# A fill behind 33 instead of 10 row stores, and two larger powers in place of three

## The chip, the cores and the metric

The kernel runs on one core of a Trainium2 chip. The metric is the device time of one launch in microseconds. One launch computes a whole transformer layer on 4 sequences of 1024 tokens with 128 features each, 4096 tokens in all. The engines are TensorE (PE), VectorE (DVE), ScalarE (ACT), GpSimd (POOL) and SyncE (SP), which here only issues transfers.

## The reference, cut to what matters

```python
x = layernorm(x + attention(x))            # linear attention, 16 heads of 8, 32 features per head
x = layernorm(x + experts(x))              # over the last axis, eps 1e-5

def experts(x):
    scores = x @ wr + br                   # 8 experts
    expert_id = argmax(scores, axis=-1)    # one expert per token
    h = gelu(x @ w1[e] + b1[e])            # 128 -> 512, exact gelu, for each expert e
    y = h @ w2[e] + b2[e]                  # 512 -> 128
    return y[expert_id]

def layernorm(x):
    return (x - mean(x)) / sqrt(var(x) + 1e-5)
```

Everything is float32.

## The kernel before, in words

The first half (about 140 us) computes the attention in 8 groups of 512 tokens and scatters the rows, sorted by expert, to a table `sorted_rows` in HBM. With each row goes its token number.

The second half is the part that the change touches. The sorted rows are cut in 39 tiles of 128 rows (`NT` = 39, tiles 0 to 38). Each tile belongs to one expert. For a tile:

- SP loads the tile's rows (`load_rows`, L423) and the expert's first weights (`load_weights`, L428).
- PE turns the rows (`turn`, L818), multiplies by the first weights (`up`, L825) and by the second (`down`, L838). The PE runs step s as turn(s + 2), up(s + 1), down(s).
- ACT copies the turned rows (L991) and applies gelu (L1001).
- DVE adds the product to the row (`add_row`, L1331), adds the bias of the next tile (`add_bias`, L1325), takes mean and variance (`row_statistics` L1335, `row_moments` L1339) and, some steps later, normalises the row in place (`normalise_tile`, L1376: subtract the mean, multiply by 1/sqrt(var + eps)). Step s of DVE is headed by `add_row(s)`.
- POOL stores the tile's rows to their places in the output with an indirect transfer (`store`, L580). `out_dram` is the output; the rows of tiles 0 to 12 lie in `xs`, those of tiles 13 to 38 in `x_all`.

Behind a store stands, for some tiles, a fill: `keep_apart` (L575) sets a scratch tile `apart` of 128 x 408 words to zero. Nothing reads it. The same fill stands between some of the scatters of the first half. A fill waits for the fill before it, and for nothing else.

The factor 1/sqrt(var + eps) comes in three ways. For tiles 6 to 28 DVE works it out itself with Newton steps (`root`, L1347 on; tables `ROOTS` and `ROOT_FROM`). For the tiles of `BATCHES`, POOL raises var + eps to the power -0.5 for all tiles of a batch in one instruction (`inverse_deviations`, L569); DVE forms var + eps for it once the last tile of the batch has its variance (`add_row_epsilon`, L1345, tile `ve`). For tiles 37 and 38 ACT works it out.

Each engine runs its instructions strictly in the order written. POOL's order in this half is: for each tile t, the power that `POWER_BEFORE` puts ahead of it, then store(t), then the fill if there is one. DVE's order is set by `NORMALISED_IN`, which names for each step the tiles that are normalised at its end. The last batch is normalised outside of that table: its first tile behind `add_row(37)`, the others behind the variance of tile 37. The kernel ends when all 39 stores have landed (SP's wait on `stored`, L461).

Rows without a token carry a number past the last token, and the store drops them.

Of the kernel before, what the change touches and what calls it, by code (L numbers as in the profile page):

```python
# [33 lines left out]
def build(nc, x, w_qkv, proj, w_out, b_out, wr, br, w1, b1, w2, b2, out):  # L34
    B, N, D = x.shape
    H, HD, F = proj.shape
    E, _, FF = w1.shape
    T = B * N // P
    TB = N // P
# [19 lines left out]
    with ctx:  # L59
# [290 lines left out]
        def rank_slots(g):  # L350
# [7 lines left out]
        GA, GB = 4, 6  # L358
        NA, NB = [-((E * (P - 1) - g * GT * P) // P) for g in (GA, GB)]
        assert NA < XS < NB < NT and (NT - XS) * RW <= T * D and (NB - XS) * RW <= 2 * GT * D  # L360
        BATCHES = [range(0, 6), range(29, 32), range(32, 34), range(34, 37)]
        ROOTS = [range(t, t + 4) for t in range(6, 26, 4)] + [range(26, 29)]
        ROOT_OF = {t: n for n, tiles in enumerate(ROOTS) for t in tiles}
        ROOT_STEPS = 12
        ROOT_FROM = {tiles[-1] + 1 + i: (n, 4 * i) for n, tiles in enumerate(ROOTS) for i in range(ROOT_STEPS // 4)}
        ALONE = BATCHES[-1][-1] + 1
        assert ALONE == NT - 2
        LAST_OF = {tiles[-1]: j for j, tiles in enumerate(BATCHES)}
        BATCH_OF = {t: j for j, tiles in enumerate(BATCHES) for t in tiles}
        LAST_ROWS = len(BATCHES[-1])  # L370
        MOST_ROWS = max(len(tiles) for tiles in BATCHES)
        NORMALISED_IN = {s: (s - 6,) for s in range(6, 28)}
        NORMALISED_IN |= {28: (22, 23), 29: (24,), 30: (25,), 31: (26,), 32: (27, 28), 33: (29, 30), 34: (31,), 35: (32, 33)}
        POWER_BEFORE = {27: 1, 30: 2, 34: 3}
        assert MOST_ROWS <= 6
        assert sorted(t for tiles in NORMALISED_IN.values() for t in tiles) == list(range(ALONE - LAST_ROWS))
        assert all(BATCHES[BATCH_OF[t]][-1] <= s if t in BATCH_OF else ROOTS[ROOT_OF[t]][-1] + 3 <= s
                   for s, tiles in NORMALISED_IN.items() for t in tiles)


        def row_slot(t):

            return xs[:, t, :] if t < XS else xs_more[:, t - XS, :]
# [81 lines left out]
        def _(pool):  # L465
# [100 lines left out]
            def inverse_deviations(j):  # L566
                at = slice(BATCHES[j][0], BATCHES[j][-1] + 1)
                pool.wait_ge(ve3_ready, j + 1)
                g_.tensor_tensor(rstd3[:, at], ve3[:, at], minus_half[:, 0:len(BATCHES[j])], ALU.pow).then_inc(rstd3_ready, 1)  # L569
# [3 lines left out]
            def keep_apart():  # L573
                reach(pool, apart_set, kept[0])
                g_.memset(apart[:, :], 0.0).then_inc(apart_set, 1)  # L575
                kept[0] += 1

            def store(t):
                pool.wait_ge(y_ready, t + 1)
                g_.indirect_dma_start(out=out_rows, out_offset=bass.IndirectOffsetOnAxis(ap=row_slot(t)[:, D:D + 1].bitcast(I32), axis=0),  # L580
                                      in_=row_slot(t)[:, 0:D], in_offset=None, bounds_check=last_token,
                                      oob_is_err=False).then_inc(stored, 16)
                if t < 10:
                    keep_apart()

            def pair_sum(u):
# [29 lines left out]
            for t in range(NT):  # L616
                if t in POWER_BEFORE:
                    inverse_deviations(POWER_BEFORE[t])
                store(t)
# [425 lines left out]
        def _(dve):  # L1045
# [281 lines left out]
            def add_row(t):  # L1327
                row = row_slot(t)[:, 0:D]
                dve.wait_ge(xb3_ready, t + 1)
                dve.wait_ge(y_pre, t + 1)  # L1330
                v.tensor_tensor(row, y_bank[t % 4][:, 0:D], row, ALU.add).then_inc(yx_ready, 1)  # L1331

            def row_statistics(t):
                dve.wait_ge(yx_ready, t + 1)
                v.bn_stats(stats3[:, :], row_slot(t)[:, 0:D]).then_inc(stats3_ready, 1)  # L1335
# [34 lines left out]
            def normalise_tile(t):  # L1370
                row = row_slot(t)[:, 0:D]
                if t in ROOT_OF:
                    dve.wait_ge(guess_step, ROOT_STEPS * (ROOT_OF[t] + 1))
                else:
                    dve.wait_ge(rstd3_ready, BATCH_OF[t] + 1)
                v.tensor_scalar(row, row, mv3[:, t, 0:1], rstd3[:, t:t + 1], ALU.subtract, ALU.mult).then_inc(y_ready, 1)  # L1376
# [262 lines left out]
            last = BATCHES[-1]  # L1639
# [4 lines left out]
            row_moments(NT - 2)  # L1644
            normalise_tile(last[1])
            normalise_tile(last[2])
            add_row(NT - 1)
            row_statistics(NT - 1)
            row_moments(NT - 1)
# [36 lines left out]
```

## Time and profile before

| what | value |
|---|---|
| device time, median of 3 runs | 212.07 us (211.93 to 212.42) |
| the profiled execution's own time | 212.14 us |
| its span in the profile | 210.4 us |
| granted TensorE clock over the span | 0.984 of full speed |
| PE busy | 192.7 us, 92% |
| DVE busy | 162.3 us, 77% |
| ACT busy | 145.8 us, 69% |
| POOL busy | 128.6 us, 61% |
| start of the first store (tile 0) | 148.44 us |
| start of the last store (tile 38) | 207.84 us |

The span runs from the first to the last record. 1.7 us of the device time lie outside of it. Every time of an event is counted from the start of the span. In a timeline row the first number is the start, the second the duration, and the brackets give how long the engine stood idle before it and what ended that ("issue" means that the profile shows nothing that it waited for).

### The profile page before, as it was taken

What the parts mean: (1) busy time and instruction counts of PE and PEld (TensorE: products, weight loads), DVE (VectorE), ACT (ScalarE), POOL (GpSimd) and SP (SyncE); (2) the same over time, 40 slices, a digit from 0 to 9 for tenths busy, and PEclk for the clock granted to TensorE, in tenths of its full rate; (3) what the DMA queues carried; (4) which work ended last, traced back from release to release, by engine and by line L of the source; (5) the groups of instructions that cost most, each with busy time, mean ns of one, the idle gap of its engine ahead of it and who ended that gap; (6) DMA issues with size and microseconds to landing.
All of it is one profiled execution on the core that took longest, in us unless ns stands there. A gap on an engine that the chain in (4) does not pass through costs nothing.

```text
span 210.4 us, 6070 instructions
## 1 busy us (share of the span) xinstructions
PE 192.7 (92%) x1691; PEld 153.0 (73%) x1698; DVE 162.3 (77%) x628; ACT 145.8 (69%) x379; POOL 128.6 (61%) x175
## 2 busy tenths in 40 slices
PE   7998999999999999999998898979999999999910
PEld 2687888888776455655462398969999999998910
DVE  1467788687675699999999967878998876786651
ACT  3387888887766768778875567877677666766650
POOL 8523244251459510666774669789998775468875
PEclk9999999999999999999999999999999999999985
DMA  4799999999999000011013766487788688782010
GB/s 107 204 362 415 402 403 396 398 393 401 358 294 249 1 0 3 15 39 51 26 40 90 215 180 209 140 201 210 221 213 240 182 212 242 200 228 78 29 37 7
DMA packets 28417, 40.46 MB, mean 192 GB/s; under 512 B 3497, under 2 KB 18126, under 8 KB 28384
## 3 DMA queue, kind: packets, MB, share of 16 engines
q1 hardware_dynamic: 26112, 35.80, 54.9%
q0 software_dynamic: 2272, 4.27, 5.8%
q8 instruction: 15, 0.25, 0.5%
q14 instruction: 18, 0.15, 0.2%
HBM read 17.95 MB, written 22.56 MB: 193 GB/s over the span
## 4 chain that ended last, share of the span: by engine, by line
PE 62%; DVE 12%; issue 8%; DMA 7%; POOL 3%; SPq 3%; ACT 3%; DVEq 0%; ACTq 0%
PE pair L319 18%; PE pair L825 13%; PE pair L838 9%; PE bank L672 6%; DMA xs<-sorted_rows 3%; PE bank L838 3%; POOL out_dram L580 3%; DMA x_all<-sorted_rows 2%; PE pair L818 2%; PE pair L642 2%; PE bank L652 2%; DVE qfeat L1118 2%; PE bank L752 1%; SPq L311 1%; SPq L428 1%
## 5 line engine op out<-in xcount | busy, mean ns | idle before, releaser
L1001 ACT ACTIVATE qfeat<-pair,w_sb 128x128 f32<-128x128 f32 x156 | 44.7, 368 | 21.3 <-PE pair L825 19.8
L825 PE MATMUL pair<-xsT,w_slot 128*128 128x128 f32 x312 | 41.6, 277 | 0.5
L552 POOL DMA_INDIRECT sorted_rows<-x,dest x32 | 32.2, 1007 | 13.3 <-DVE dest L1229 6.4
L825 PEld LDWEIGHTS pair<-xsT,w_slot 128*128 128x128 f32 x312 | 37.8, 192 | 1.5 <-issue 1.5
L319 PE MATMUL pair<-wkv_part,xT_all 128*128 128x256 f32 x192 | 34.1, 321 | 1.6 <-ACT vals L924 0.8
L591 POOL TENSOR_TENSOR ksum<-kfeat 128x512 f32<-128x512 f32 x12 | 16.3, 1355 | 31.3 <-DVE kfeat L1089 31.3
L580 POOL DMA_INDIRECT out_dram<-x_all x26 | 25.7, 989 | 12.5 <-DVE x_all L1376 9.0
L319 PEld LDWEIGHTS pair<-wkv_part,xT_all 128*128 128x128 f32 x192 | 28.5, 188 | 5.0 <-issue 5.0
L838 PE MATMUL pair<-w_sb,qfeat 128*128 x232 | 30.8, 276 | 0.6 <-DVE res L1146 0.6
L838 PEld LDWEIGHTS pair<-w_sb,qfeat 128*128 128x128 f32 x232 | 28.2, 192 | 0.9 <-issue 0.9
L319 PE MATMUL pair<-xT_all,wq_part 128*128 128x512 f32 x72 | 24.2, 456 | 0.0
L937 ACT ACTIVATE qexp<-pair,minus_one 128x512 f32<-128x512 f32 x24 | 16.5, 689 | 8.4 <-PE pair L319 8.4
L1089 DVE SCALAR_TENSOR_TENSOR kfeat<-pair,qexp 128x512 f32<-128x512 f32 x16 | 11.0, 690 | 10.4 <-ACT vals L924 6.7
L1118 DVE SCALAR_TENSOR_TENSOR qfeat<-pair,qexp 128x512 f32<-128x512 f32 x24 | 16.3, 681 | 2.5 <-ACT qexp L937 2.4
L533 POOL TENSOR_TENSOR rstd<-var_eps,minus_half 128x4 f32<-128x4 f32 x8 | 8.4, 1054 | 15.9 <-DVE var_eps L1165 15.8
L319 PEld LDWEIGHTS pair<-xT_all,wq_part 128*128 128x128 f32 x72 | 13.9, 193 | 1.6
L914 ACT ACTIVATE qexp<-pair,zero 128x512 f32<-128x512 f32 x16 | 11.0, 690 | 5.0 <-PE pair L319 3.8
L580 POOL DMA_INDIRECT out_dram<-xs x13 | 12.8, 984 | 2.4 <-issue 2.4
L970 ACT ACTIVATE x<-res,shift,rstd 128x128 f32<-128x128 f32 x32 | 14.0, 489 | 0.1
L991 ACT COPY xsT<-pair 128x128 f32<-128x128 f32 x39 | 10.9, 278 | 3.8 <-PE pair L818 3.7
L1080 DVE TENSOR_SCALAR qexp<-qexp 128x512 f32<-128x512 f32 x16 | 11.6, 722 | 1.6 <-ACT qexp L918 1.1
L672 PE MATMUL bank<-kfeat,vals 128*32 128x128 f32 x256 | 12.5, 278 | 0.0
(203 smaller groups left out, 409.4 us busy)
## 6 DMA issues: line engine op xcount, KB each, us to landing
sorted_rows<-pad_rows SPq DMA_DIRECT2D x11, 1584.0 KB, 21.3
w_slot<-in_L_ffn_w_dram SPq DMA_DIRECT2D x39, 256.0 KB, 3.4
x_all<-in_L_attn_x_dram SPq DMA_DIRECT2D x8, 256.0 KB, 5.5
w_sb<-in_L_ffn_w_dram SPq DMA_DIRECT2D x4, 512.0 KB, 13.9
x_all<-sorted_rows SPq DMA_DIRECT2D x26, 66.0 KB, 2.6
xs<-sorted_rows SPq DMA_DIRECT2D x13, 66.0 KB, 2.6
w_sb<-in_L_ffn_b_dram SPq DMA_DIRECT2D x1, 512.0 KB, 7.7
sorted_rows<-x,dest POOLq DMA_INDIRECT x32, 2.8
```

Of the source, the lines that this page charges most:

```text
L319: last = nc.tensor.matmul(out[:, to], weights[:, w, :], moving[:, m, of], start=(start and w + m == 0), stop=(w == 1))
L552: g_.indirect_dma_start(out=sorted_rows, out_offset=bass.IndirectOffsetOnAxis(ap=dest[:, ring, i:i + 1], axis=0), in_=x1[:, ring, i, :], i ...
L580: g_.indirect_dma_start(out=out_rows, out_offset=bass.IndirectOffsetOnAxis(ap=row_slot(t)[:, D:D + 1].bitcast(I32), axis=0), in_=row_slot( ...
L591: g_.tensor_tensor(ksum[:, n % 2, :], kfeat[:, at, :], kfeat[:, at + 1, :], ALU.add).then_inc(ksum_ready, 1)
L672: last = mm(kv_bank[heads, a * P:(a + 1) * P], weights(heads), feats[:, k * P:(k + 1) * P], start=start, stop=stop, skip_group_check=True)
L825: last = mm(h_bank[t % 2][:, k * P:(k + 1) * P], w1_slot[:, t % WB, k * P:(k + 1) * P], xsT[:, t % 2, :], start=True, stop=True)
L838: last = mm(y_bank[t % 4][:, 0:D], hT[:, t % 2, k * P:(k + 1) * P], w2_sb[:, bass.ds(w_at[t] + k * D, D)], start=(k == 0), stop=(k == FC - 1))
L937: a_.activation(qexp[:, (n + 2) % QB, :], q_bank[n % QB][:, :], ACT.Exp, bias=minus_one[:, :]).then_inc(q_exp, 1)
L970: a_.activation(x1[:, g % XR, i, 0:D], res[:, par, i, :], ACT.Identity, bias=shift[:, par, i:i + 1], scale=rstd[:, par, i:i + 1]).then_inc ...
L1001: a_.activation(hT[:, t % 2, k * P:(k + 1) * P], h_bank[t % 2][:, k * P:(k + 1) * P], ACT.Gelu, bias=w2_sb[:, bass.ds(w_at[t] + (FF + D + ...
L1080: v.tensor_scalar(kexp[:, t % 3, :], kexp[:, t % 3, :], 1.0, None, ALU.min).then_inc(k_min, 1)
L1118: v.scalar_tensor_tensor(qfeat[:, g % 2, k, :], q_bank[n % QB][:, :], 1.0, qexp[:, (n + 2) % QB, :], ALU.max, ALU.min).then_inc(q_done, 1)
```

## The change

Four places are edited.

```diff
@@ tables of the second half
-        BATCHES = [range(0, 6), range(29, 32), range(32, 34), range(34, 37)]
+        BATCHES = [range(0, 6), range(29, 33), range(33, 37)]
...
-        NORMALISED_IN |= {28: (22, 23), 29: (24,), 30: (25,), 31: (26,), 32: (27, 28), 33: (29, 30), 34: (31,), 35: (32, 33)}
-        POWER_BEFORE = {27: 1, 30: 2, 34: 3}
+        NORMALISED_IN |= {28: (22,), 29: (23,), 30: (24,), 31: (25, 26), 32: (27,), 33: (28,), 34: (29, 30), 35: (31,), 36: (32,)}
+        POWER_BEFORE = {27: 1, 33: 2}
@@ store(t), GpSimd
-                if t < 10:
+                if t < 33:
                     keep_apart()
@@ end of the vector engine's program
             normalise_tile(last[1])
             normalise_tile(last[2])
+            normalise_tile(last[3])
             add_row(NT - 1)
```

There are 23 more fills, behind the stores of tiles 10 to 32. The powers for 29 to 31, 32 to 33 and 34 to 36 become two, for 29 to 32 and 33 to 36. The first still stands before store 27; the second and last now stands before store 33, where the last stood before store 34. Several normalisations move by a step.

POOL from store 27 on, before. `rstd` is the tile with the factors, `ve` the one with var + eps; the row of 128x3 words is a power for three tiles:

```order
L580 DMA out_dram<-x_all 4096x128 x14
L569 TENSOR_TENSOR rstd<-ve,minus_half 128x3
L580 DMA out_dram<-x_all 4096x128 x3
L569 TENSOR_TENSOR rstd<-ve,minus_half 128x2
L580 DMA out_dram<-x_all 4096x128 x4
L569 TENSOR_TENSOR rstd<-ve,minus_half 128x3
L580 DMA out_dram<-x_all 4096x128 x5
```

POOL from the fill behind store 30 on, in the changed kernel:

```order
L575 MEMSET apart 128x408
L580 DMA out_dram<-x_all 4096x128
L575 MEMSET apart 128x408
L580 DMA out_dram<-x_all 4096x128
L575 MEMSET apart 128x408
L569 TENSOR_TENSOR rstd<-ve,minus_half 128x4
L580 DMA out_dram<-x_all 4096x128 x6
```

Behind the last power there stood five stores, now six; ahead of it there is now a fill behind every store.

DVE at the end of step 31 and in step 32, as a difference. `mv` holds mean and variance, L1376 is a normalisation, L1345 forms var + eps of a batch:

```order
-L1345 TENSOR_SCALAR ve<-mv 128x3
-L1376 TENSOR_SCALAR x_all<-x_all,mv,rstd 128x128
-L311 TENSOR_LOAD w_tab
-L1331 TENSOR_TENSOR x_all<-pair,x_all 128x128
-L1325 ISA
-L1325 TENSOR_TENSOR x_all<-x_all,w_sb 128x128
-L1335 BN_STATS stats<-x_all 128x6
-L1339 BN_AGGR mv<-stats 128x2
 L1376 TENSOR_SCALAR x_all<-x_all,mv,rstd 128x128 x2
 L311 TENSOR_LOAD w_tab
+L1331 TENSOR_TENSOR x_all<-pair,x_all 128x128
```

Step 31 ended with the var + eps of tiles 29 to 31 and one normalisation (tile 26). It now ends with two (tiles 25 and 26), and the var + eps comes in step 32, for four tiles.

## Rows read from the trace of the kernel before

**Rows 1.** The page: busy time, share of the span and instructions of each engine.

```profile
PE 192.7 (92%) x1691; PEld 153.0 (73%) x1698; DVE 162.3 (77%) x628; ACT 145.8 (69%) x379; POOL 128.6 (61%) x175
```

**Rows 2.** The chain that ended last, two pieces: start, us, what.

```profile
184.50 5.20 DMA x_all<-sorted_rows
...
197.50 0.99 POOL out_dram L580
```

**Rows 3.** POOL's timeline: start, us, instruction, idle before it.

```profile
148.44 1.00 POOL L580 DMA_INDIRECT out_dram<-xs  x1 [0.16 <-issue]
...
150.06 0.99 POOL L580 DMA_INDIRECT out_dram<-xs  x1 [0.17 <-issue]
...
164.47 0.98 POOL L580 DMA_INDIRECT out_dram<-xs  x1 [0.17 <-issue]
165.76 0.98 POOL L580 DMA_INDIRECT out_dram<-xs  x1 [0.30 <-issue]
...
183.72 0.98 POOL L580 DMA_INDIRECT out_dram<-x_all  x1 [1.04 <-DVE x_all L1376]
...
189.42 0.98 POOL L580 DMA_INDIRECT out_dram<-x_all  x1 [0.84 <-DVE x_all L1376]
...
191.50 1.04 POOL L580 DMA_INDIRECT out_dram<-x_all  x1 [0.19 <-issue]
...
200.08 0.98 POOL L580 DMA_INDIRECT out_dram<-x_all  x1 [0.31 <-issue]
201.05 0.91 POOL L569 TENSOR_TENSOR rstd<-ve,minus_half 128x3 f32<-128x3 f32 x1
202.64 1.04 POOL L580 DMA_INDIRECT out_dram<-x_all  x1 [0.67 <-DVE x_all L1376]
203.98 0.99 POOL L580 DMA_INDIRECT out_dram<-x_all  x1 [0.30 <-issue]
...
207.84 0.98 POOL L580 DMA_INDIRECT out_dram<-x_all  x1 [0.30 <-issue]
```

**Rows 4.** POOL's waits, 164 to 204 us: total, times, longest.

```profile
POOL out_dram L580 <- DVE x_all L1376: 9.0, 14, 1.2
```

**Rows 5.** The fills: shortest, median and longest in ns, first and last start.

```profile
L575 POOL MEMSET apart<- x20: 452/465/484, 127.2 to 163.8; 128x408 f32 x20
```

**Rows 6.** DVE's timeline, step 28 to the end.

```profile
183.09 0.60 DVE L1376 TENSOR_SCALAR x_all<-x_all,mv,rstd 128x128 f32<-128x128 f32 x2
...
185.01 0.34 DVE L1376 TENSOR_SCALAR x_all<-x_all,mv,rstd 128x128 f32<-128x128 f32 x1
...
186.76 0.56 DVE L1376 TENSOR_SCALAR x_all<-x_all,mv,rstd 128x128 f32<-128x128 f32 x1
...
188.81 0.34 DVE L1376 TENSOR_SCALAR x_all<-x_all,mv,rstd 128x128 f32<-128x128 f32 x1
...
192.33 0.29 DVE L1331 TENSOR_TENSOR x_all<-bank,x_all 128x128 f32<-128x128 f32 x1 [1.31 <-PE bank L838]
...
198.96 0.17 DVE L1345 TENSOR_SCALAR ve<-mv 128x3 f32<-128x3 f32 x1
...
202.00 0.35 DVE L1376 TENSOR_SCALAR x_all<-x_all,mv,rstd 128x128 f32<-128x128 f32 x1 [1.91 <-POOL rstd L569]
...
205.50 0.35 DVE L1637 TENSOR_SCALAR x_all<-x_all,mv,rstd 128x128 f32<-128x128 f32 x1
```

**Rows 7.** POOL's powers for four tiles in the first half, ns.

```profile
L533 POOL TENSOR_TENSOR rstd<-var_eps,minus_half x8: 1020/1041/1165, 78.2 to 132.1; 128x4 f32<-128x4 f32 x8
```

**Rows 8.** The normalisations, ns, 148 to 164 us (fills) and 165 to 190 us.

```profile
L1376 DVE TENSOR_SCALAR xs<-xs,mv,rstd x9: 315/726/917, 148.4 to 161.6; 128x128 f32<-128x128 f32 x9
L1376 DVE TENSOR_SCALAR x_all<-x_all,mv,rstd x14: 314/343/564, 165.9 to 188.8; 128x128 f32<-128x128 f32 x14
```

**Rows 9.** TensorE's weight loads, at 177.9 us.

```profile
177.90 0.97 PEld L825 LDWEIGHTS pair<-xsT,w_slot 128*128 128x128 f32 x8 [0.28 <-issue]
```

**Rows 10.** DVE's waits for PE, 165 to 190 us: total, times, longest.

```profile
DVE x_all L1331 <- PE pair L838: 5.0, 10, 0.8
```

## The prediction

> **What bounds the kernel now.** I read the busy shares first. PE is busy for 92% of the span and POOL for 61% [rows 1], which would make POOL's work look free. But a share is a mean over the whole span, and the change touches only the last 60 us, so the chain that ended last comes next. It runs over PE until about 196 us and is on POOL's stores from 197.50 [rows 2] to the end. POOL's timeline then shows why [rows 3]. The first store starts at 148.44, late against PE, which has done many tiles by then. POOL works off this backlog, overtakes, and then waits for DVE's normalisations: 14 waits, 9.0 us in all [rows 4]. After store 26 (189.42) it is again without slack, because a power costs it about a store's time, and the last six stores follow each other with nothing between them but POOL's own spacing. The kernel ends with store 38 at 207.84 plus 1.6 us to the end of the span.
>
> So the question is how POOL's own sequence of 39 stores grows, and how much of the growth falls into its waits for DVE.
>
> **The spacing of stores.** With a fill behind each, stores 0 to 10 start from 148.44 to 164.47: 16.03 / 10 = 1.603 us. Without, stores 10 and 11 start at 164.47 and 165.76: 1.29 us (the last three gaps, 203.98 to 207.84, give 1.287) [rows 3]. A fill takes 0.465 us [rows 5], but the idle gap ahead of the next store shrinks from 0.30 to 0.17 us, so a fill costs 0.32 us. 23 fills are 7.3 us of POOL. They are worth this only where POOL does not wait.
>
> **Stores 10 to 26.** From 164.47, stores go at 1.603 us. Store 22 would start at 164.47 + 12 x 1.603 = 183.71. In the trace it starts at 183.72, released by a normalisation (183.09, the first of the two) that stays where it is, in step 28 [rows 3, 6]. So the twelve fills behind tiles 10 to 21 just eat the waits and cost nothing that lasts. Now the moved normalisations count. Tile 23 goes from step 28 to 29, tile 24 from 29 to 30, tile 25 from 30 to 31, into the places at 185.01, 186.76 and 188.81. A store starts 0.27 us after its normalisation ends (188.81 + 0.34 = 189.15, store at 189.42). Store 23: 185.01 + 0.34 + 0.27 = 185.62 (POOL alone would be ready at 185.32). Store 24: 186.76 + 0.56 + 0.27 = 187.59 (POOL: 187.22). Store 25: 189.42 (POOL: 189.19). Store 26 then follows at POOL's spacing, 191.02, where it started at 189.42. So 1.60 us are lost here, of which the moved step of tile 25 is the cause as much as the fills: POOL alone, never waiting, would have store 26 at 164.47 + 16 x 1.603 = 190.12.
>
> **Stores 27 to 32, with the first power.** Store 26 takes 0.98 and its fill 0.47, and with a handover of 0.02 the power starts at 192.49. Its input is there: tile 32's variance belongs to step 32, and step 33 began at 192.33 [rows 6]. Four tiles take 1.04 us (the median of eight powers of that shape [rows 7]), until 193.53. Store 27 starts 0.19 later, as after the old power (191.50 [rows 3]), at 193.72. That store takes 1.04 instead of 0.98, so store 28 is at 195.38, and four gaps of 1.603 bring store 32 to 201.79. Its row is normalised by about 199.4, behind the var + eps of tile 36 at 198.96, so nothing waits for DVE here.
>
> **The end.** 201.79 + 0.98 + 0.47 + 0.02 = 203.26 starts the last power, until 204.30. In the trace the last power began at 201.05, ended at 201.96, DVE's normalisation of the batch's first tile started at 202.00, and its store at 202.64, 0.68 after the power's end [rows 3, 6]. The same wait is now in front of store 33: 204.98. Then 1.34 to the next (202.64 to 203.98) and four gaps of 1.287: store 38 at 211.47, against 207.84. Six stores stand behind this wait instead of five. DVE is blocked until 204.30 too, but its chain to the last tile has room: tile 38's row was normalised at 205.50 + 0.35 = 205.85 [rows 6], 3.9 after the old power's end, and one more normalisation (about 0.3) makes it 208.5, against a store at 211.47.
>
> Sum so far: +3.63 us.
>
> **What the fills do to DVE.** The normalisations take 726 ns (median of 9) while fills run and 343 ns (median of 14) afterwards [rows 8]. An instruction of DVE is held while a fill is under way. This reaches the path only where POOL waits for DVE, which is tiles 23 to 25, and only the last counts. The fill behind store 24 runs from 188.57 to 189.04 and covers the start of tile 25's normalisation (188.81) by 0.23 us. The other bounds are 0 (the shortest of the nine took 315 ns) and 0.38 (the difference of the medians). I take 0.23: total +3.86.
>
> The Trainium skill (page "SBUF — State Buffer", section "SBUF: two separate sides") says that DVE and GpSimd share one pair of ports as an exclusive lock, and that whichever starts first keeps it for the whole instruction while the other is fully blocked. By that rule the wait is the rest of the running fill, 0.23 here; by the medians alone it would be 0.38 and the sum 0.15 longer. The trace agrees with a block in kind, but its longest, 917 ns, is 0.57 over the undisturbed median and more than one whole fill.
>
> **Elsewhere.** The order of PE, ACT and SP is untouched. DVE has slack while it waits for PE: 5.0 us in 10 waits on one of its tiles [rows 10], 0.5 us per wait, and the fills would take 0.38 of it per tile. If this cover went, every tile would slip. The transfer that PE waited for around 184.50 took 5.20 us [rows 2], and PE stood still for about 0.8 us (DVE's wait of 1.31 at 192.33 against its usual 0.5). An earlier delay of 0.28 is at 177.90 [rows 9]. Both may come out differently under other spacings of the stores. Only the earlier one is ahead of tile 25's normalisation, so at most 0.3 us hang on it.
>
> The profiled execution took 212.14 us, 1.7 more than its span: 212.14 + 3.86 = 216.0. It is 0.07 above the median of the runs, so the forecast is 215.9.
>
> **Bounds.** Low: POOL never waits for DVE, -0.90 and -0.23, which is +2.73 and 214.8. High: 0.38 in place of 0.23 (+0.15), an idle gap of 0.17 before each power as before a store (+0.30), the longest power of 1.165 twice (+0.25): +4.56 and 216.6.
>
> **The rivals.**
>
> (a) *POOL alone sets it.* Tiles 23 to 25 are ready in time because PE and DVE run earlier. For it speaks that 0.28 us of delay at 177.90 may go; against it that PE's steady steps give no more, which gets only to +3.3. Its end is 214.8, with what lies between at 215.4.
>
> (b) *DVE falls behind.* The fills take more than its 0.5 us of slack per tile, adds of rows slip, PE has to wait for its banks. For it: a median of +0.38 per tile in the normalisation alone, with other instructions on top. Against it: in the chain of waits PE hands over to PE alone between 150 and 164 us, where the fills already run. At 0.08 us a tile over 16 tiles it costs 1.3: 217.3.
>
> (c) *The fills are hidden and only the powers cost.* Then store 32 waits for its row, normalised at about 199.1 to 199.4 in step 36, and starts at 199.7. Power from 200.7 to 201.7, store 33 at 202.4, store 38 at 208.9: +1.05, 213.2. Against it stands the steady 1.603.
>
> (d) *Not slower.* The fills cost nothing, and spreading the stores also removes both of PE's delays (0.28 and 0.8 us). Everything in (c) then starts 1.1 earlier, store 38 at 207.8, and the time is 212.1. The place is the row load at 184.50, and it would decide only if stores with fills were spaced at 1.29 or less. Nothing in the trace shows that.
>
> **How the numbers follow.** The forecast has 0.73, (a) with all between 214.8 and 215.4 0.13, (b) 0.08, (c) 0.04, (d) 0.02. The range is 214.9 to 216.7: it holds the forecast with its bounds and most of (a). A change under 0.2% (0.4 us) could not be told from none. Faster 0.01, same 0.02, slower 0.97.
>
> **What would show it.** Right: 43 fills; stores from 10 to 22 at 1.60 us without waits for DVE; store 26 near 191.0 to 191.3; one power near 192.5 and one near 203.4, each about 1.04; store 38 near 211.5 to 211.9. Wrong: waits for DVE between stores 10 and 22, or the last power earlier than 202.5, or PE's last product later than in the trace of before by more than a few tenths.

## The result and the profile after

The changed kernel takes 215.64 us in the median of 10 runs (213.52 to 217.16), the kernel before 211.71 us in the median of 10 runs beside it. The ratio is 1.016, 95% interval 1.012 to 1.020. The medians are over all runs and the ratios leave out the runs of a slower state (here those over 1.5% above the fastest), so the ratio is a little smaller than that of the medians. In a second measurement the ratio was 1.018 (1.012 to 1.024). By the two ratios the change costs 3.4 and 3.8 us, by the medians 3.9 and 3.4, and the forecast was 3.8.

The page of the changed kernel, its span and the busy times, against [rows 1]:

```profile
span 215.7 us, 6091 instructions
...
PE 193.1 (90%) x1691; PEld 153.2 (71%) x1698; DVE 164.7 (76%) x627; ACT 145.4 (67%) x379; POOL 138.5 (64%) x197
```

PE has done the same work in the same number of instructions. POOL has 22 instructions more (23 fills, one power less) and is busy 9.9 us longer. That is still only 64% of the span, and nothing in these shares says that the kernel got slower by way of POOL.

This trace comes from the longest execution of the kernel (217.41 us); its first store is at 148.59 and store 26 at 192.78. Part of that is not the change. PE's turns of a tile, one in each step, in the timeline of the changed kernel (start, us, instruction):

```profile
152.81 0.33 PE L818 MATMUL pair<-ident,x_all 128*128 128x128 f32 x1
155.16 0.33 PE L818 MATMUL pair<-ident,x_all 128*128 128x128 f32 x1
157.48 0.27 PE L818 MATMUL pair<-ident,x_all 128*128 128x128 f32 x1
```

An undisturbed step is 1.90 us. Here are 2.35 and 2.32. Summed over the steps, this execution lost 2.0 us so, most of it between 152 and 162 us, where the kernel before has the same fills. I summed the same excess in the other traces: 1.2 us before (at 177 and 187 to 192), 2.0 here, and in the experiments below 1.4 (e1), 0.6 (e2), 0 (e3), 0.7 (e4), 0 (e5), 0.7 (e6), 0.8 (e7), 0.9 (a2), 1.3 (e8) and 1.2 (e9). Five of them (e2, e7, a2, e8, e9) have it behind the turns of tiles 18 and 19, the others elsewhere or nowhere, with fills and without. A second trace of the same changed kernel has 0.9 where the first has 2.0, so the size belongs to the execution more than to the kernel. The trace to compare with is therefore the second one (a2 below). The clock explains none of the difference: the granted clock is 1.00 in every stretch up to 198 us, before and in both traces of the changed kernel, and falls only behind that, where PE has little left to do (means of 0.76 before, 0.73 and 0.63).

The POOL timeline of that second trace:

```profile
148.08 1.00 POOL L580 DMA_INDIRECT out_dram<-xs  x1 [0.17 <-issue]
...
183.51 0.99 POOL L580 DMA_INDIRECT out_dram<-x_all  x1 [0.16 <-issue]
...
185.71 0.98 POOL L580 DMA_INDIRECT out_dram<-x_all  x1 [0.76 <-DVE x_all L1376]
...
189.16 0.98 POOL L580 DMA_INDIRECT out_dram<-x_all  x1 [0.36 <-DVE x_all L1376]
...
190.76 0.98 POOL L580 DMA_INDIRECT out_dram<-x_all  x1 [0.17 <-DVE x_all L1376]
...
192.13 1.07 POOL L569 TENSOR_TENSOR rstd<-ve,minus_half 128x4 f32<-128x4 f32 x1
...
201.52 0.98 POOL L580 DMA_INDIRECT out_dram<-x_all  x1 [0.17 <-issue]
...
202.88 1.06 POOL L569 TENSOR_TENSOR rstd<-ve,minus_half 128x4 f32<-128x4 f32 x1
204.62 1.04 POOL L580 DMA_INDIRECT out_dram<-x_all  x1 [0.67 <-DVE x_all L1376]
205.96 0.99 POOL L580 DMA_INDIRECT out_dram<-x_all  x1 [0.30 <-DVE x_all L1376]
...
211.13 0.98 POOL L580 DMA_INDIRECT out_dram<-x_all  x1 [0.30 <-issue]
```

These are stores 0, 22, 23, 25 and 26, the first power, store 32, the second power, and stores 33, 34 and 38. Counted from store 0, which takes out the different start of the two executions:

| event | forecast | second trace of after | before [rows 3] |
|---|---|---|---|
| store 22 | 35.27 | 35.43 | 35.28 |
| store 23 | 37.18 | 37.63 | 36.56 |
| store 25 | 40.98 | 41.08 | 39.16 |
| store 26 | 42.58 | 42.68 | 40.98 |
| first power | 44.05 | 44.05 | 41.97 |
| store 32 | 53.35 | 53.44 | 50.35 |
| last power | 54.82 | 54.80 | 52.61 |
| store 38 | 63.03 | 63.05 | 59.40 |

(The forecast column is without the 0.23 us that were added for DVE. The column of before holds two events, stores 25 and 32, that are not among the rows shown and come from the same view, and the store 23 of 185.00 and the power of 190.41.)

Three lines of the same trace's waits, from 140 us to the end (total, times, longest):

```profile
DVE x_all L1376 <- POOL rstd L569: 5.3, 1, 5.3
...
DVE x_all L1331 <- PE pair L838: 4.4, 10, 0.8
...
POOL out_dram L580 <- DVE x_all L1376: 3.1, 10, 0.8
```

POOL waits for DVE 3.1 us where it waited 9.0 in the same stretch (all of them are the 9.0 of [rows 4]). The single wait of 5.3 us is DVE at the end, blocked by the late last power; it was 1.91 us [rows 6]. At the end the roles have changed: DVE and PE are ready, POOL is late. DVE has not become idler on the way there. In this stretch it waits for PE 4.4 us on the banks `pair` and 1.9 on `bank`, against 6.9 and 2.8 before; in the window of [rows 10] the line reads 2.6 us in 6 waits, against 5.0 in 10.

**A second scale.** The table counts from store 0, and PE stands differently against store 0 in each execution. Where DVE's normalisations release the stores, PE is the better origin. These are PE's turns of tile 33 (the one in step 31) in the traces of before, of e2 below, and of a2:

```profile
185.47 0.27 PE L818 MATMUL pair<-ident,x_all 128*128 128x128 f32 x1
...
184.31 0.27 PE L818 MATMUL pair<-ident,x_all 128*128 128x128 f32 x1
...
184.99 0.27 PE L818 MATMUL pair<-ident,x_all 128*128 128x128 f32 x1
```

Counted from this turn, the traces of one kernel agree to 0.03 us from store 25 on, whatever PE lost in them (the changed kernel has store 25 at 4.20 and 4.17, store 38 at 26.11 and 26.14). The numbers of the experiments on this scale stand together behind the last of them.

### The profile page after: what moved, and what is told of

It reads as the page before. It is cut to its first block, busy times and chain, and to the rows that moved or that the text cites. A ratio compares the mean times of both kernels' runs of the same rounds, so it can differ in the third digit from the quotient of the medians.

```text
span 215.7 us, 6091 instructions
## 1 busy us (share of the span) xinstructions
PE 193.1 (90%) x1691; PEld 153.2 (71%) x1698; DVE 164.7 (76%) x627; ACT 145.4 (67%) x379; POOL 138.5 (64%) x197
## 4 chain that ended last, share of the span: by engine, by line
PE 65%; DVE 12%; issue 8%; DMA 4%; POOL 4%; SPq 3%; ACT 3%; DVEq 0%; ACTq 0%
PE pair L319 17%; PE pair L825 15%; PE pair L838 10%; PE bank L672 6%; DMA xs<-sorted_rows 3%; PE bank L838 3%; POOL out_dram L580 3%; PE pair L818 2%; PE bank L652 2%; DVE qfeat L1118 2%; PE pair L642 2%; PE bank L752 1%; SPq L428 1%; SPq L311 1%; PE pair L775 1%
## 5 line engine op out<-in xcount | busy, mean ns | idle before, releaser
L575 POOL MEMSET apart<- 128x408 f32 x43 | 20.2, 469 | 0.0
L1376 DVE TENSOR_SCALAR x_all<-x_all,mv,rstd 128x128 f32<-128x128 f32 x24 | 10.8, 489 | 5.4 <-POOL rstd L569 5.3
```

## The experiments

The theory is that of the prediction: the end is set by POOL's own sequence of stores. A fill costs 0.32 us where POOL does not wait and nothing where it does; the moved normalisations and the last power with six stores behind it make the rest. Each ratio below is against the kernel before, timed on the same chip.

**e1: the fills alone.** The kernel before with

```diff
-                if t < 10:
+                if t < 33:
```

> The kernel before with fills behind stores 0 to 32 and the old powers and normalisations. Theory (POOL's own sequence sets the end, a fill costs 0.32 us wherever POOL does not wait): stores run at 1.60 us from 148.4, store 26 near 190.1, the three powers still there, store 38 near 211.0 in the trace against 207.8, so +3.2 us over the kernel before. Rival (the powers and the moved normalisations make most of the loss): below +1.5 us. Rival (the fills are hidden in POOL's waits): within 0.4 us of before.

Measured: 215.45 us against 211.80 us, ratio 1.018 (1.015 to 1.022), that is 3.8 us of 211.8. From its POOL timeline, store 0, store 26, the first power, store 27, and store 38:

```profile
147.85 1.00 POOL L580 DMA_INDIRECT out_dram<-xs  x1 [0.17 <-issue]
...
190.52 0.98 POOL L580 DMA_INDIRECT out_dram<-x_all  x1 [0.17 <-issue]
191.90 0.97 POOL L569 TENSOR_TENSOR rstd<-ve,minus_half 128x3 f32<-128x3 f32 x1
193.07 1.10 POOL L580 DMA_INDIRECT out_dram<-x_all  x1 [0.20 <-issue]
...
211.45 0.98 POOL L580 DMA_INDIRECT out_dram<-x_all  x1 [0.30 <-issue]
```

The fills alone cost as much as the whole change, within the intervals; the expected 3.2 us lie inside this one (3.1 to 4.7). From store 26 to store 38 there are 20.93 us, where the steps of the prediction with the old powers give 20.9. From store 0 to 26 there are 42.67 where it has 41.68. The other 1.0 comes with PE's delays of 1.4 us in this trace: store 22 waited for its normalisation (0.36 us idle), and behind it the stores follow each other at 1.60. The rivals (under 1.5 us, hidden) fall.

**e2: the powers and moved normalisations alone.** The changed kernel with

```diff
-                if t < 33:
+                if t < 10:
```

> The changed kernel with fills behind stores 0 to 9 only, so the powers, the batches and the moved normalisations alone. Theory: store 32 waits for its own normalisation in step 36, store 33 must wait for the last power and six stores follow it: store 38 about 1.0 us later than before, +1.0 us. Rival (fewer powers save POOL one instruction of 0.8 us, nothing else counts): -0.8 to 0 us. The two parts do not add up: 3.2 and 1.0 alone, 3.6 together, since both use up the same slack of POOL.

Measured: 212.59 us, ratio 1.0042 (1.0015 to 1.0069), which is 0.9 us. Store 26, stores 32 and 33 with the power between them, and store 38:

```profile
189.39 0.98 POOL L580 DMA_INDIRECT out_dram<-x_all  x1 [0.30 <-issue]
...
198.12 0.98 POOL L580 DMA_INDIRECT out_dram<-x_all  x1 [0.30 <-issue]
199.09 1.07 POOL L569 TENSOR_TENSOR rstd<-ve,minus_half 128x4 f32<-128x4 f32 x1
200.83 1.04 POOL L580 DMA_INDIRECT out_dram<-x_all  x1 [0.67 <-DVE x_all L1376]
...
207.33 0.98 POOL L580 DMA_INDIRECT out_dram<-x_all  x1 [0.30 <-issue]
```

The size is what was expected, the mechanism is not. The expectation put the loss at the end: store 32 held by its normalisation, and six stores behind the power. But store 32 followed store 31 at POOL's spacing (0.30 us idle), and although six stores stand behind the power and its 0.67 us of wait, the whole stretch from store 26 (189.39 here) to store 38 is 17.94 us, against 18.42 before (207.84 - 189.42). With one power fewer the end is 0.48 us shorter. The loss lies ahead of store 26. Counted from PE's turn of tile 33, store 26 comes at 5.08 us here and came at 3.95 before (189.42 - 185.47): tile 25 is normalised one step later, and store 26 has to follow store 25. That is 1.13 later and 0.48 shorter, 0.65 us in all, inside the interval of the times (0.3 to 1.5).

0.9 and 3.8 alone are 4.7 against the 3.4 to 3.8 of both together. The sum is not clear of the intervals, but the direction is the one that a shared slack gives, and the scale of PE's turn gives it too: 0.65 and 3.40 alone, 3.75 together.

**e3: the fills up to store 21.** The changed kernel with `t < 22`.

> The changed kernel with fills behind stores 0 to 21. Theory: the twelve fills behind 10 to 21 only eat POOL's waits for DVE, so the time is that of the powers alone (+1.0 us), and the eleven behind 22 to 32 make the rest. Rival (every fill costs its 0.32 us): about +3.9 us less 11 x 0.32 = 3.5, so +0.4, or 12 x 0.32 = 3.8 over the powers alone. Rival (the fills delay VectorE's normalisations and through them everything): between, +1.5 to +2.5 us.

Measured: 212.36 us, ratio 1.0047 (1.0015 to 1.0079), the same as e2. Stores 0, 22, 26 and 38:

```profile
148.16 1.00 POOL L580 DMA_INDIRECT out_dram<-xs  x1 [0.16 <-issue]
...
183.47 0.98 POOL L580 DMA_INDIRECT out_dram<-x_all  x1 [0.17 <-issue]
...
189.40 0.98 POOL L580 DMA_INDIRECT out_dram<-x_all  x1 [0.30 <-issue]
...
207.33 0.98 POOL L580 DMA_INDIRECT out_dram<-x_all  x1 [0.31 <-issue]
```

Store 22 comes 35.31 us after store 0, against 35.28 before: twelve more fills, 3.8 us of POOL's time, and no delay. From store 25 on it is e2 to a few hundredths of a microsecond, counted from PE's turn. This is the clearest of the runs. The twelve fills behind 10 to 21 cost nothing and the eleven behind 22 to 32 carry the loss. That the twelve are free rests on what comes behind them. In this execution PE ran without a delay, and against PE's turn store 22 comes 0.9 us later than before, with no wait ahead of it (0.17 us idle). The waits ahead of stores 23 to 25 (0.33, 0.48 and 0.88 us idle), which the moved normalisations leave there, make it good. The run also tells against a loss by way of DVE from these twelve fills: its normalisations between 165 and 190 us took 456 ns in the median here against 340 in e2, and the time is the same.

**e4: tiles 23 to 26 normalised as early as before.** The changed kernel with

```diff
-        NORMALISED_IN |= {28: (22,), 29: (23,), 30: (24,), 31: (25, 26), 32: (27,), 33: (28,), 34: (29, 30), 35: (31,), 36: (32,)}
+        NORMALISED_IN |= {28: (22, 23), 29: (24,), 30: (25,), 31: (26,), 32: (27,), 33: (28,), 34: (29, 30), 35: (31,), 36: (32,)}
```

> The changed kernel, but tiles 23 to 26 normalised in the steps of before (28, 29, 30, 31), all else as changed. Theory: POOL does not wait for tiles 23 to 25 any more, store 26 at 190.1 in place of 191.0, and the whole kernel ends about 0.9 us earlier than the changed one, +2.7 us over before. Rival (these waits are not on the path, or the fills set DVE back anyway): same time as the changed kernel.

Measured: 214.56 us, ratio 1.0136 (1.0098 to 1.0174), 2.9 us. Stores 0, 26 and 38:

```profile
147.98 1.00 POOL L580 DMA_INDIRECT out_dram<-xs  x1 [0.17 <-issue]
...
190.03 0.99 POOL L580 DMA_INDIRECT out_dram<-x_all  x1 [0.17 <-issue]
...
210.47 0.98 POOL L580 DMA_INDIRECT out_dram<-x_all  x1 [0.30 <-issue]
```

Store 26 comes 42.05 us after store 0, 0.63 earlier than in the second trace of the changed kernel, and store 38 62.49 after it, 0.56 earlier. The two executions differ in PE's delays (0.7 and 0.9 us), so the scale of PE's turn is the fairer one: 0.80 us earlier at store 26 and 0.73 at store 38. The sign is the theory's, the size four fifths of the 0.9. The timed ratios differ by 0.25 to 0.45%, inside their intervals, so in the times the effect is not shown; the traces show it with one execution each.

**e5: the added fills made small.** The changed kernel with fills of 16 words behind stores 10 to 32:

```diff
-                    keep_apart()
+                    keep_apart(408 if t < 10 else 16)
...
-                g_.memset(apart[:, :], 0.0).then_inc(apart_set, 1)
+                g_.memset(apart[:, 0:words], 0.0).then_inc(apart_set, 1)
```

> The changed kernel with the 23 added fills cut from 128 x 408 to 128 x 16 words; the first ten stay. Theory (what counts is POOL's time): a fill this small fits into the 0.30 us that stand between two stores anyway, stores go at 1.29 to 1.4 us, and the time is that of the powers alone, +0.8 to +1.3 us over before. Rival (any instruction between two stores costs the same handover, or stores are slowed by the waits on the fills' own semaphore): +3 us or more, as the changed kernel.

Measured: 212.41 us, ratio 1.0040 (1.0006 to 1.0075). Two stores with a small fill between them:

```profile
165.93 0.98 POOL L580 DMA_INDIRECT out_dram<-xs  x1 [0.18 <-issue]
166.90 0.14 POOL L575 MEMSET apart<- 128x16 f32 x1
167.22 0.98 POOL L580 DMA_INDIRECT out_dram<-xs  x1 [0.18 <-issue]
```

The spacing is 1.29 us with the fill as without. 0.14 us of fill and 0.18 of handover fill just the 0.30 us that stand between two stores anyway. Between two stores it is the duration of the fill that costs, not one more instruction or its semaphore. Ahead of a power it is not shown to be free: from store 26 to store 38 it is 18.18 us, against 17.94 in e2, with 0.14 of it in a longer first power (1.21 us). e2, e3 and e5 agree to 0.07%, and what they share is the powers and the moved normalisations.

**e6: the last power one store earlier.** If the end is a chain of POOL with a wait behind the last power, the kernel before can be made faster by giving POOL something to do in that wait:

```diff
-        POWER_BEFORE = {27: 1, 30: 2, 34: 3}
+        POWER_BEFORE = {27: 1, 30: 2, 33: 3}
```

> The kernel before with its last power (tiles 34 to 36) ahead of store 33 instead of store 34; nothing else moved. Theory (the end is a chain of POOL: last power, 0.68 us of wait for DVE, stores): the power's input is there at about 199.1, store 33 now fills the 0.68 us in which POOL waited, and the kernel is 0.4 to 0.5 us faster than before. Rival (the order of the last power does not matter, the landing of the last stores or PE sets the end): within 0.2 us of before. Rival (store 33 is pushed back and the tail with it): +0.8 us.

Measured: 210.78 us, ratio 0.9972 (0.9937 to 1.0008). Stores 32, the power, and stores 33 and 34:

```profile
198.96 0.98 POOL L580 DMA_INDIRECT out_dram<-x_all  x1 [0.30 <-issue]
199.93 0.92 POOL L569 TENSOR_TENSOR rstd<-ve,minus_half 128x3 f32<-128x3 f32 x1
201.03 1.04 POOL L580 DMA_INDIRECT out_dram<-x_all  x1 [0.18 <-issue]
202.37 0.99 POOL L580 DMA_INDIRECT out_dram<-x_all  x1 [0.30 <-DVE x_all L1376]
```

From store 32 to store 34 it is 3.41 us. Before it was 3.85: 1.29 from store 32 to store 33, and 202.64 - 200.08 = 2.56 from there to store 34 [rows 3]. The 0.44 us are what was expected. The time alone, with an interval that holds 1, did not decide.

**e7: no fills behind stores.** The kernel before with `t < 0`.

> The kernel before without any fill behind a store (those between the scatters stay). Theory: POOL overtakes PE about four tiles earlier and then waits for DVE instead, so the end is the same, within 0.4 us of before. Rival (fills cost their time everywhere): 10 x 0.32 = 3.2 us faster. Rival (fills keep the stores out of the way of the row and weight loads): slower than before by 0.5 us or more, with PE waiting longer for loads between 148 and 165 us.

Measured: 211.45 us, ratio 1.0008 (0.9972 to 1.0045). Stores 10 and 12:

```profile
161.03 0.98 POOL L580 DMA_INDIRECT out_dram<-xs  x1 [0.30 <-issue]
...
164.03 0.98 POOL L580 DMA_INDIRECT out_dram<-xs  x1 [0.73 <-DVE xs L1376]
```

POOL reaches store 10 three microseconds earlier (12.94 us after store 0, which is at 148.09, against 16.03) and by store 12 waits for DVE. The end is the same: 22.36 us from PE's turn of tile 33 to store 38, against 22.37 before. No help from the fills to the loads can be seen either. What ten fills do or spare here is within -0.3% and +0.45%.

**a2: the changed kernel again.** This is the second trace above.

> The changed kernel once more, on the chip of the runs beside it. Theory: about +3.4 to +3.9 us over before. Its trace shows whether the 1.7 us that PE lost before tile 26 in the first trace belong to the change (then store 26 is near 192.8 again) or to that execution (then it is near 191.0).

Measured: 215.21 us against 211.81 us, ratio 1.018 (1.012 to 1.024). Store 26 is at 190.76, so the 1.7 us belonged to the first execution.

**e8 and e9: the early power, twice more.** e8 is e6 with `t < 0` for the fills, e9 is e6 again.

> The kernel before with its last power ahead of store 33 and without any fill behind a store. Theory: the fills behind stores change nothing, the early power gives its 0.4 to 0.5 us, so 0.2 to 0.25% faster than before, the same as with the early power alone. Rival (the early power gives nothing): ratio 1.000.

> The early power alone once more, on the chip of the run beside it: theory 0.2 to 0.25% faster than before; the first time it was 0.28% with an interval that held 1.0.

Measured: e8 210.98 us against 211.46, ratio 0.9967 (0.9939 to 0.9994); e9 211.36 us, ratio 0.9978 (0.9949 to 1.0007). Three measurements give 0.9972, 0.9967 and 0.9978. Only e8's interval excludes 1. All three lie where 0.44 us put them (0.9979) or a little lower. The traces are clearer: from store 26 to store 38 it is 17.91 us in e6, e8 and e9 alike, and 18.42 in the two kernels with the power ahead of store 34 (before and e7). I take the early power as a small gain of 0.2 to 0.3%, shown by the traces and supported by the times. It is the one change here that is likely better than both kernels.

**All runs on the scale of PE's turn of tile 33** (us; the last two columns are store 38 against before by one trace each, and what the timed runs say with their interval):

| run | store 26 | from store 26 to 38 | store 38 | against before | timed |
|---|---|---|---|---|---|
| before | 3.95 | 18.42 | 22.37 | | |
| e7, no fills | 3.94 | 18.42 | 22.36 | 0.0 | +0.2 (-0.6 to 1.0) |
| e6, e8, e9, early power | 3.95 | 17.91 | 21.86 | -0.5 | -0.6, -0.7, -0.5 (each within 0.6 to 0.8 either way) |
| e2, powers and moved normalisations | 5.08 | 17.94 | 23.02 | +0.65 | +0.9 (0.3 to 1.5) |
| e3, with fills to 21 | 5.09 | 17.93 | 23.02 | +0.65 | +1.0 (0.3 to 1.7) |
| e5, with small fills | 5.09 | 18.18 | 23.27 | +0.9 | +0.8 (0.1 to 1.6) |
| e1, fills alone | 4.84 | 20.93 | 25.77 | +3.4 | +3.8 (3.1 to 4.7) |
| e4, changed, tile 25 earlier | 4.97 | 20.44 | 25.41 | +3.0 | +2.9 (2.1 to 3.7) |
| changed, first trace | 5.79 | 20.32 | 26.11 | +3.7 | +3.4 (2.5 to 4.3) |
| changed, second trace (a2) | 5.77 | 20.37 | 26.14 | +3.8 | +3.8 (2.6 to 5.1) |

Of the 3.75 us of the change, 1.8 lie ahead of store 26 and 1.9 behind it. e1 and e4 have fills behind the same stores, and e4, with two powers in place of three, needs 0.5 us less from store 26 on. No run has the larger powers with every normalisation in its old step, so what they would gain alone is not measured in time; 0.5 us is an estimate from these two traces and from 17.94 against 18.42 in e2 and before.

## Why the prediction was right, point by point

**The spacing.** 1.603 us with a fill and 1.29 without held (ten stores with fills took 16.02 to 16.14 us in all traces that have them), and e5 showed that the 0.32 us are the fill's duration less what fits in the gap.

**Stores 10 to 26.** The step "the twelve fills behind tiles 10 to 21 just eat the waits and cost nothing that lasts" was tested by e3 and holds for this kernel. Store 26 was forecast 42.58 us after store 0 and came at 42.68. That closeness is in part luck: the forecast took over how PE stood against store 0 in one execution, and e1, where nothing moved tile 25, has 42.67 in a trace in which PE lost more. Counted from PE's turn, the forecast has store 26 at 3.95 + 1.60 = 5.55, or 5.78 with the 0.23 us for DVE, and it came at 5.77. The share of tile 25's later normalisation (0.9) is 0.8 by e4.

**The powers and the end.** From store 26 to store 38 the forecast has 20.45 us, and the two traces of the changed kernel have 20.37 and 20.32. Inside, two errors cancel in part: the power behind a fill starts 1.37 us after its store and not 1.47, and it takes 1.06 to 1.07 and not 1.04. (The prediction's "last six stores" that follow each other before are five, 34 to 38, as it counts them later.) The wait of 0.68 ahead of store 33 was met (0.67 idle), as was "six stores stand behind this wait instead of five". But those six stores are not a loss of the power change: with the same fills the old powers take 20.93 us (e1), half a microsecond more.

**What the fills do to DVE.** This term (0.23 us) was mis-sized; it came out at 0.37, and a term of -0.15 that the sum does not have cancelled the excess. Without fills around it (e3) the two normalisations of step 31 start at 187.49, 3.18 us after PE's turn, and store 25 at 188.11. In the second trace of the changed kernel they start at 188.21, 3.22 us after it, and store 25 at 189.16, so 4.17 after PE's turn and not 3.80. The fill behind store 24 runs from 188.33 to 188.80:

```profile
187.49 0.60 DVE L1376 TENSOR_SCALAR x_all<-x_all,mv,rstd 128x128 f32<-128x128 f32 x2
...
188.21 0.74 DVE L1376 TENSOR_SCALAR x_all<-x_all,mv,rstd 128x128 f32<-128x128 f32 x2
188.33 0.47 POOL L575 MEMSET apart<- 128x408 f32 x1
```

Store 25 less the 0.27 us of handover puts the end of tile 25's normalisation at 188.89, 0.09 behind the fill's. So the mechanism of the prediction, a normalisation held until the fill ends, is met at the tile that counts. (In the first trace POOL itself was no earlier: store 25 is at 4.20, with 0.16 us idle ahead of it.) Its 0.23 came from the place of that fill in the sum's timeline; here it was 0.37, just under the upper bound of 0.38. The missing term is the place of tile 25. The prediction gave it the place of tile 26 before (store at 3.95 after PE's turn). Without fills tile 25 comes 0.15 earlier, at 3.80: the var + eps of a batch, which stood right ahead of that place in step 31 (188.73), now comes in step 32. 0.37 - 0.15 is 0.22, and 0.23 was forecast: two errors that cancel. Over all normalisations from 165 to 190 us, with a fill behind each store, the trace has 346 ns in the median and 852 at most:

```profile
L1376 DVE TENSOR_SCALAR x_all<-x_all,mv,rstd x14: 315/346/852, 165.5 to 188.5; 128x128 f32<-128x128 f32 x14
```

So 726 ns is not what a fill makes of every normalisation. It depends on where the two meet (last section).

**The rivals.** (a) POOL alone: e4 comes nearest to it and is 0.4 us above its 41.68 at store 26, since its store 22 still waited for DVE. (b) DVE falls behind: it has less slack (6.3 us of waits for PE instead of 9.7), but PE was not slowed by it; in the second trace PE's steps are 1.89 or 1.90 from 160 us on, but for one of 1.93. (c) only the powers cost: the time of e2, e3 and e5 is near it (0.9 us against 1.05), but not by its mechanism, store 32 waiting for its row, and the changed kernel is not there. (d) not slower: excluded by both intervals. (Two small slips of the recorded text change nothing here: (b) and (c) are added to the profiled 212.14 and not to the median of 212.07, and the range begins at 214.9, 0.1 above the low bound that it is said to hold.)

**The signs of being wrong.** In the first trace two of them were met: POOL waits for DVE up to store 22 (0.36 us idle ahead of stores 18, 21 and 22 and 0.97 ahead of store 20), and PE's last product is 0.6 us later than before (200.22 against 199.60). Neither is there in the second trace, where PE lost 0.9 us and not 2.0.

**What I left out.** The range of one kernel's own runs, 3.6 us here. The traces have delays of PE of 0 to 2.0 us, which are of that size. Their cause was not tested and stays open.

## What to carry to other kernels

An engine's idle time is a budget that ends: place by place, work added to it is free until the engine no longer waits, and full price from there on, so find that place in the timeline before you add or price anything. At the end of a kernel count what stands behind the last wait: a power one store earlier filled that wait and was a gain of half a microsecond. When a change has two parts, split the chain at an event between them before you name the one that costs; here the end with the larger powers is shorter, and the normalisations moved with them cost more than that. Compare traces by intervals between events of the same chain, not by their ends, when a single execution can be 2 us off, and choose as the origin the engine that the stretch waits for.

## What the hardware showed that was not expected

A vector instruction can be held before the fill's record begins. In the trace of the kernel before, a store, a normalisation and the fill behind the store:

```profile
151.66 0.98 POOL L580 DMA_INDIRECT out_dram<-xs  x1 [0.17 <-issue]
151.97 0.73 DVE L1376 TENSOR_SCALAR xs<-xs,mv,rstd 128x128 f32<-128x128 f32 x1
152.63 0.47 POOL L575 MEMSET apart<- 128x408 f32 x1
```

and in that of e7, where no fill is behind the store, the same pair, and all ten normalisations from 148 to 164 us (shortest, median, longest in ns):

```profile
149.40 0.99 POOL L580 DMA_INDIRECT out_dram<-xs  x1 [0.30 <-issue]
149.71 0.34 DVE L1376 TENSOR_SCALAR xs<-xs,mv,rstd 128x128 f32<-128x128 f32 x1
...
L1376 DVE TENSOR_SCALAR xs<-xs,mv,rstd x10: 314/340/381, 148.1 to 163.4; 128x128 f32<-128x128 f32 x10
```

Both normalisations start 0.31 us after a store starts. Without a fill the one takes 0.34 us. With a fill queued it takes 0.73 and ends at 152.70: 0.40 us before the fill's record ends, and 0.06 after the store's. A store without a fill behind it can do this too, if the normalisation starts later in it. From the trace of the kernel before:

```profile
170.91 0.98 POOL L580 DMA_INDIRECT out_dram<-x_all  x1 [0.31 <-issue]
171.41 0.53 DVE L1376 TENSOR_SCALAR x_all<-x_all,mv,rstd 128x128 f32<-128x128 f32 x1
```

It ends at 171.94, 0.05 us after the store. Over the twelve traces, from 145.5 to about 192 us, the single normalisations sort by how long after the start of a store they start:

| behind the store | start after the store's start | normalisations | they take | they end |
|---|---|---|---|---|
| no fill | 0 to 0.40 us | 17 | 0.31 to 0.35 us | undisturbed |
| no fill | 0.43 to 0.57 us | 10 | 0.46 to 0.61 us | 0.05 to 0.06 after the store |
| no fill | 0.70 to 0.88 us | 11 | 0.31 to 0.35 us | undisturbed |
| fill of 408 words | 0 to 0.06 us | 6 | 0.32 to 0.35 us | undisturbed |
| fill of 408 words | 0.11 to 0.66 us | 93 | 0.37 to 0.92 us, one 0.31 | 0.02 to 0.06 after the store, but for that one |
| fill of 408 words | 0.77 to 0.80 us | 4 | 0.32 to 0.35 us | undisturbed |
| fill of 408 words | 0.85 to 0.95 us | 8 | 0.56 to 0.66 us | 0.53 to 0.54 after the store, that is about 0.05 after the fill |

So a normalisation is held until the store ends, or until the fill ends, and a fill in the queue makes the part of the store in which that happens begin between 0.06 and 0.11 us, instead of between 0.40 and 0.43. Starts and ends on POOL are rough in this profile, so the fill may really run earlier than shown, or hold something while it is queued; no run here tells these apart. The Trainium skill (page "SBUF — State Buffer", section "SBUF: two separate sides") has, of a vector instruction in a 2-port mode and a GpSimd instruction, the one that starts second blocked until the other ends. Whether these normalisations run in such a mode, no run here shows. The ends of the held normalisations agree with that, 0.05 us behind a store or a fill; that a fill whose record has not begun makes a store hold more does not follow from it, and there the text goes by the measurement. What is shown is that the fills make the difference between the two traces: without them the median between 148 and 164 us falls from 726 to 340 ns, with stores running in both.
